# Rotary embedding by exchanging partitions with DMAs in place of a second product with swapped weights

**Profiler page.** One profiled execution on the slowest core, in us unless ns is written; L12 is line 12 of the kernel. 1 busy time (PEld: TensorE's weight loads), 2 busy tenths in 40 slices (PEclk: granted clock), 3 DMA queues, 4 the chain that ended last, 5 costly groups with the idle time before them and its releaser, 6 DMA issues.

```text
span 1461.3 us, 24139 instructions
## 1 busy us (share of the span) xinstructions
PE 1106.8 (76%) x7135; PEld 811.5 (56%) x7194; DVE 842.7 (58%) x2165; ACT 583.6 (40%) x2252; POOL 735.9 (50%) x988
## 2 busy tenths in 40 slices
PE   3999898996268936999999959988888884498300
PEld 2666666664257734776777646665566653377300
DVE  3878888885124334666666447788888762134121
ACT  0554554454034413555555506444445441244100
POOL 1235666655765135555553122355656556561375
PEclk9999999999579967999999979999999995699755
DMA  5677776656134310111111001231311111243222
GB/s 150 141 173 177 179 178 148 146 127 138 44 98 131 91 44 24 30 31 31 32 33 21 15 8 27 73 84 50 86 39 41 42 32 51 73 134 106 71 62 55
DMA packets 110956, 117.42 MB, mean 80 GB/s; under 512 B 16368, under 2 KB 96368, under 8 KB 110832
## 3 DMA queue, kind: packets, MB, share of 16 engines
q1 hardware_dynamic: 86608, 57.91, 14.9%
q10 hardware_dynamic: 12960, 34.87, 11.4%
q0 software_dynamic: 11264, 23.09, 5.8%
HBM read 57.82 MB, written 58.00 MB: 79 GB/s over the span
## 4 chain that ended last, share of the span: by engine, by line
PE 40%; POOL 13%; issue 10%; DVE 5%; POOLq 2%; DMA 1%; ACT 1%; ACTq 0%; DVEq 0%
PE ps L807 6%; PE ps L870 6%; PE ps L768 6%; PE ps L786 5%; POOL shared L1627 4%; PE ps L889 4%; PE ps L682 3%; POOLq L456 2%; PE ps L741 2%; POOL qT L1442 2%; PE ps L881 2%; PE ps L860 2%; PE ps L708 2%; PE ps L802 2%; POOL routed L1533 2%
## 5 line engine op out<-in xcount | busy, mean ns | idle before, releaser
L1306 ACT ACTIVATE prob<-ps,shift 128x128 f32<-128x128 f32 (+1 forms) x768 | 311.8, 420 | 155.9 <-DVE shift L1045 154.7
L1042 DVE TENSOR_REDUCE top<-ps 128x4 f32<-128x512 f32 (+1 forms) x192 | 183.2, 954 | 67.5 <-PE ps L741 26.6
L1442 POOL TENSOR_TENSOR qT<-rot_a,rot_b 128x256 f32<-128x256 f32 x128 | 93.1, 727 | 212.1 <-DVE rot_b L1002 211.1
L1328 ACT ACTIVATE yraw<-ps 128x256 f32<-128x256 f32 (+1 forms) x192 | 66.1, 345 | 310.9 <-PE ps L802 219.3
L1050 DVE COPY pT<-ps 128x512 f32<-128x512 f32 x192 | 132.1, 688 | 95.6 <-PE ps L786 94.0
L682 PE MATMUL ps<-xT,wf 128*128 128x256 f32 x640 | 170.2, 397 | 10.5 <-DVE pT L1050 7.9
L786 PE MATMUL ps<-tb,prob 128*128 128x128 f32 x1152 | 170.1, 284 | 5.7 <-ACT prob L1306 3.6
L786 PEld LDWEIGHTS ps<-tb,prob 128*128 128x128 f32 x1152 | 124.2, 142 | 68.3 <-issue 61.6
L1306 ACT ACTIVATION_READ_ACCUMULATOR prob<-ps,shift 128x1 f32 x768 | 157.6, 205 | 0.0
L1533 POOL DMA_INDIRECT routed<-row_out,row_at x128 | 130.8, 1022 | 25.0 <-issue 24.0
L682 PEld LDWEIGHTS ps<-xT,wf 128*128 128x128 f32 x640 | 117.6, 195 | 40.2 <-DVE pT L1050 14.2
(11 more groups left out here) (153 smaller groups left out, 1893.3 us busy)
## 6 DMA issues: line engine op xcount, KB each, us to landing
routed<-nothing ACTq DMA_DIRECT2D x16, 2048.0 KB, 12.1
spread<-turned SPq DMA_DIRECT2D x64, 256.0 KB, 4.2
answers<-yraw SPq DMA_DIRECT2D x48, 256.0 KB, 2.3
shared<-in_w_up SPq DMA_DIRECT2D x32, 256.0 KB
qT<-routed SPq DMA_DIRECT2D x96, 64.0 KB, 2.0
shared<-in_w_down SPq DMA_DIRECT2D x32, 128.0 KB
routed<-row_out,row_at POOLq DMA_INDIRECT x128
turned_both<-rT SPq DMA_DIRECT2D x16, 128.0 KB, 3.0
```

The lines of the kernel that those rows point to most:

```text
L1042: dve.tensor_reduce(top1[:, s % 2, :], score_view(L, s, lt), AX.X, ALU.max, negate=True)\
L1306: last = act.activation(prob[:, s % 4, h, 0:keys(lt)], score_view(L, s, lt)[:, h, :], ACT.Exp, bias=shift[:, lt % 2, one:one + 1], accum_o ...
L1442: pool.tensor_tensor(qT[:, par, block_of(L, i), :], rot_a[:, i % 2, :], rot_b[:, i % 2, :], ALU.add)\
```

**Old kernel.**

| | before |
|---|---|
| median of three runs (lowest, highest) | 1464.88 us (1464.24, 1465.74) |
| the profiled execution, its span | 1463.25 us, 1461.3 us |
| mean granted TensorE clock | 0.908 |
| TensorE matmul busy | 1106.8 us (76%) |
| VectorE busy | 842.7 us (58%) |
| ScalarE busy | 583.6 us (40%) |
| GpSimd busy | 735.9 us (50%) |

**Task.**

```python
def _apply_rope(x, sin, cos):
    x1, x2 = (x[..., ::2], x[..., 1::2])
    out = jnp.stack([x1 * cos - x2 * sin, x1 * sin + x2 * cos], axis=-1)
    return out.reshape(x.shape)
...
H, KV, DH = (16, 4, 64)
h = _rmsnorm(x, attn_norm_w)
qkv = h @ qkv_w + qkv_b
q = qkv[..., :H * DH]...          # 16 heads of 64
k = qkv[..., H * DH:H * DH + KV * DH]...   # 4 heads of 64
q = _apply_rope(q, sin, cos)
k = _apply_rope(k, sin, cos)
logits = jnp.einsum('bhqd,bhkd->bhqk', q, k) / math.sqrt(DH)
# window of 128 and causal mask, softmax with a sink, y = attn @ v, projection, then the experts
...
x = x + 0.5 * ffn(layernorm(x)); x = x + attn(layernorm(x)); x = x + 0.5 * ffn(layernorm(x))
```

**Change tried.** In the feed-forward phases one rotary step now takes two blocks, both with the plain weights, so a batch has five such steps (the key pair, then four query pairs) in place of ten. VectorE writes bias plus product times sine into `rot_b` (first thing in the frame, ahead of the row maximum) and times cosine into `rot_a` (behind it). SyncE then issues two DMAs that copy the odd partitions of `rot_b` to the even ones of a new tile `swapped`, and the even to the odd. In the next frame GpSimd adds `rot_a` and `swapped` for both blocks at once, keys too. The signs of the sine table are turned. SyncE issues the second half of the normaliser's way (`spread_rows`) a frame after the first (`store_rows`). The swapped weights and biases are no longer loaded.

```diff
+                def swap_pairs(b, i):
+
+                    r = L.ropes * b + i
+                    sp.wait_ge(*S.at("sine_ready", r + 1))
+                    for n in range(2):
+                        sp.dma_start(swapped[n:P:2, r % 2, :], rot_b[1 - n:P:2, r % 2, :])\
+                            .then_inc(S[f"swapped{r % 2}"], 16)
...
                     for f, frame in enumerate(L.plan):
+                        if L.ffn:
+                            for kk, lt in at_slot(frame, [4 * lt + 7 for lt in range(4)]):
+                                spread_rows(kk, lt)
+                        for b, i, use in ropes_of(L, frame.steps):
+                            swap_pairs(b, i)
                         for kk, lt in at_slot(frame, [4 * lt + 6 for lt in range(4)]):
-                            spread_rows(kk, lt)
+                            store_rows(kk, lt)
+                            if not L.ffn:
+                                spread_rows(kk, lt)
...
                         if L.ffn:
-                            blk = block_of(L, i)
-                            pair = wf[:, W_QK + blk * P:], wf[:, W_SWAP + blk * P:]
+                            at = W_QK + block_of(i) * P
+                            pair = wf[:, at:], wf[:, at + P:]
...
+                def rotated(b, i, misc, to, angle, ready):
+
+                    r = L.ropes * b + i
+                    if i >= 2:
+                        dve.wait_ge(*S.at("q_ready" if i > 2 else "k_ready", G * b + i - 2 if i > 2 else b + 1))
+                    elif later(b):
+                        dve.wait_ge(*S.at("q_ready", G * (b - 1) + i + 3))
+                    blk = block_of(i)
+                    for n in range(2):
+                        last = dve.scalar_tensor_tensor(to[:, r % 2, n * T:(n + 1) * T], misc[:, n * T:(n + 1) * T],
+                                                        bias_col[:, blk + n:blk + n + 1], angle, ALU.add, ALU.mult)
+                    last.then_inc(S[ready], 1)
...
                     for frame in L.plan:
-                        take(L, frame.steps[0:1], front_step, tail_step)
+                        early = ropes_of(L, frame.steps[0:1])
+                        for b, i, use in early:
+                            sines(b, i, use)
+                        if not early:
+                            take(L, frame.steps[0:1], front_step, tail_step)
                         if frame.unit(0):
                             k, s = frame.unit(0)
                             row_max(k, s)
+                        for b, i, use in early:
+                            cosines(b, i, use)
...
+                def add_swapped(b, i):
+
+                    r = L.ropes * b + i
+                    pool.wait_ge(*S.at("cosine_ready", r + 1))
+                    pool.wait_ge(*S.at(f"swapped{r % 2}", 32 * (r // 2 + 1)))
+                    if later(b):
+                        pool.wait_ge(*S.at("scores_full", 8 * (b - 1)))
+                    to = qT[:, b % 2, 2 * i - 2:2 * i, :] if i else keyT[:, b % 2, :, :]
+                    pool.tensor_tensor(to.rearrange("p n t -> p (n t)"), rot_a[:, r % 2, :], swapped[:, r % 2, :], ALU.add)\
+                        .then_inc(S["q_ready" if i else "k_ready"], 1)
...
-                    for frame in L.plan:
+                    for f, frame in enumerate(L.plan):
                         for kk, lt in at_slot(frame, [4 * lt + 9 for lt in range(4)]):
                             normalise(kk, lt)
                         for b, par in ahead_at(frame, 2):
                             root(b)
+                        if f:
+                            for b, i, use in ropes_of(L, L.plan[f - 1].steps):
+                                add_swapped(b, i)
...
-            for w in (W_QK, W_SWAP):
-                act.dma_start(wf[:, w + QB * P:w + (QB + KB) * P], ffn_w[:, w + QB * P:w + (QB + KB) * P])\
-                    .then_inc(loaded_first, 16)
...
+            act.dma_start(wf[:, QB * P:(QB + KB) * P], ffn_w[:, QB * P:(QB + KB) * P]).then_inc(loaded_first, 16)
```

More of the change, by code:

```diff
@@ L104, in shape_constants @@
     sign = np.where(dim % 2 == 0, -1.0, 1.0).astype(f32)[:, None]
-    ffn = rotary(angle, DH ** -0.5, sign) + rotary(angle, 1.0, sign)
+    ffn = rotary(angle, DH ** -0.5, -sign) + rotary(angle, 1.0, -sign)
     inv = (f32(1.0) / f32(10000.0) ** (np.arange(0, HD, 2, dtype=f32) / f32(HD))).astype(f32)
@@ L149 @@
     stats=(2, 2), moments=(2, 2), pow_ready=(2, 1), rstd=(1, 1), xn_ready=(2, 0), normed=(2, 2), xT_ready=(1, 1),
-    misc_full=(31, 19), rot_ready=(20, 4), q_ready=(8, 1), kT_ready=(0, 1), k_ready=(2, 4),
+    misc_full=(26, 19), rot_ready=(0, 4), sine_ready=(5, 0), cosine_ready=(5, 0), swapped0=(80, 0), swapped1=(80, 0),
+    q_ready=(4, 1), kT_ready=(0, 1), k_ready=(1, 4),
     v_ready=(2, 2), null_ready=(0, 2), scores_full=(8, 8), rowmax=(8, 8), shift_ready=(8, 8), exp_done=(8, 8),
@@ L170 @@
 FRAME_US, SCORES_US = 5.2, 1.2
-HOLD_US = dict(turn_x=(0.6, 1.0), rope=(1.6, 1.5), value=(0.6, 2.5), null=(0.4, 0.8), weigh=(1.0, 1.0),
+HOLD_US = dict(turn_x=(0.6, 1.0), rope=(1.6, 3.0), value=(0.6, 2.5), null=(0.4, 0.8), weigh=(1.0, 1.0),
                turn_p0=(0.65, 1.5), turn_p1=(0.65, 4.0), turn_r=(0.4, 2.5), project=(2.0, 1.0), turn_h=(0.4, 2.0),
@@ L207, in __init__ @@
         self.ffn, self.signals = ffn, signals
-        self.ropes = QB + KB if ffn else 2
+        self.ropes = 1 + G if ffn else 2
         self.width = DH if ffn else VD
@@ L213, in __init__ @@
         self.lag = lag = 1 if ffn else 2
-        self.blocks = ["k0", "q0", "q1", "k1"] + [f"q{n}" for n in range(2, QB)] if ffn else ["k0", "q0"]
         rope = [("rope", i) for i in range(self.ropes)]
         value = [("value", 0), ("value", 1)]
-        self.front = [("turn_x", 0)] + (rope[:8] + value[:1] + rope[8:] + value[1:] if ffn else
+        self.front = [("turn_x", 0)] + (rope[:4] + value[:1] + rope[4:] + value[1:] if ffn else
                                         rope + value + [("null", 0), ("null", 1)])
-        at = [4, 5, 5, 6, 6, 6, 7, 8, 9, 9, 10, 10, 10] if ffn else [4, 5, 5, 6, 6, 7, 7]
+        at = [4, 5, 6, 7, 8, 9, 9, 10] if ffn else [4, 5, 5, 6, 6, 7, 7]
         self.slots = UNITS + (17 if ffn else 7)
@@ L289, in freed_by @@
         if kind == "rope":
+            if self.ffn:
+                return "cosine_ready", self.ropes * b + arg + 1
             return "rot_ready", 2 * (self.ropes * b + arg) + 2
@@ L333, in build @@
         neg_sink = sb("neg_sink", [P, H])
-        bias_col = sb("bias_col", [P, 2 * (QB + KB)])
+        bias_col = sb("bias_col", [P, QB + KB])
         null_q = sb("null_q", [P, H])
@@ L347, in build @@
         xT = sb("xT", [P, T])
-        rot_a = sb("rot_a", [P, 2, T])
-        rot_b = sb("rot_b", [P, 2, T])
+        rot_a = sb("rot_a", [P, 2, 2 * T])
+        rot_b = sb("rot_b", [P, 2, 2 * T])
+        swapped = sb("swapped", [P, 2, 2 * T])
         qT = sb("qT", [P, 2, QB, T])
@@ L449, in build @@
         moe = [Signals(expert_sems, {s: 0 for s in expert_sems}), Signals(expert_sems, EXPERT_SIGNALS)]
-        LOADS = 15, 12, 3
+        LOADS = 10, 12, 3
         ENGINES = 5
@@ L508, in fetches_at, with block_of, ropes_of @@
                         yield 2 * k + 3, 1, s - 8
[L510 to L516, removed]
+        def block_of(i):
+            return 2 * (i - 1) if i else QB
+        def ropes_of(L, steps):
+            return [(2 * k + ahead, i, use) for k, (ahead, kind, i), use in steps if kind == "rope" and L.ffn]
         def later(b):
@@ L571, in attention, with store_rows @@
                 S = L.signals
-                def spread_rows(k, lt):
+                def swap_pairs(b, i):
[4 more added lines that the diff above has]
+                            .then_inc(S[f"swapped{r % 2}"], 16)
+                def store_rows(k, lt):
                     tile, par = 4 * k + lt, lt % 2
@@ L584, in spread_rows @@
                             .then_inc(S[f"rT_stored{par}"], 16)
+                def spread_rows(k, lt):
+                    tile, par = 4 * k + lt, lt % 2
+                    turn = 2 * k + lt // 2
                     sp.wait_ge(*S.at(f"rT_stored{par}", 16 * (turn + 1)))
@@ L609, in body @@
                     for f, frame in enumerate(L.plan):
+                        if L.ffn:
[3 more added lines that the diff above has]
+                            swap_pairs(b, i)
                         for kk, lt in at_slot(frame, [4 * lt + 6 for lt in range(4)]):
-                            spread_rows(kk, lt)
+                            store_rows(kk, lt)
+                            if not L.ffn:
+                                spread_rows(kk, lt)
                         if L.ffn and 8 <= f < 8 + E:
                             load_experts((f - 8) // 2 * 2, f % 2)
+                if L.ffn:
+                    for i in range(L.ropes):
+                        swap_pairs(0, i)
                 body()
@@ L655, in _ @@
```

(65 more changed lines are left out.)

**After the run.**

| | before | after |
|---|---|---|
| median of eight runs (lowest, highest) | 1464.7 us (1462.87, 1465.74) | 1533.01 us (1526.73, 1536.95) |
| span of the profiled execution | 1461.3 us | 1533.5 us |
| mean granted TensorE clock | 0.908 | 0.868 |

A forecast was written before the change was run, and what follows sets the result against it. TensorE was taken to set the pace in both feed-forward attention stages. From 1464.9 us, 30 (second stage), 5 (first stage) and 2 (smaller first load) were subtracted, giving about 1428 us, range 1398 to 1464.

The forecast's parts named there:

- TensorE sets the pace in both stages, and half of the rotary matmuls goes: Both feed-forward attention stages: TensorE is the limit; halving 640 rotary matmuls removes about 84 us, 42 us each.
- VectorE loses 14 us: Feed-forward attention stages: VectorE drops 32 key additions of 425 ns, 14 us in all.
- About 30 us from the second stage: Second feed-forward attention: about 30 us gained, not the full 42, as VectorE cannot follow; DMA share there 0.20.
- I expect only 5 us from that stage: First feed-forward attention: only 5 us gained, as 10.5 MB of exchange beside blanking raises DMA share from 0.74 to about 0.9.
- The rival named there: First stage: late exchanges cost 4 us in most of 8 batches, VectorE's waits eat second-stage gain: about 1480 us; slower 0.13.
- 2 us from the smaller first load: Start of the kernel: the smaller first load saves 2 us.

**Why the prediction was wrong.**

The prediction said 1428 us, 37 us faster. The kernel took 1533.01 us, 68 us slower, outside the stated range of 1398 to 1464 us.

**The main cause.** In the first feed-forward phase ScalarE issues a transfer of 2 MB every fourth frame, which keeps all 16 DMA engines busy for about 12.3 us. The exchange is the new pair of DMAs that swaps odd and even partitions. An exchange issued meanwhile on SyncE's queue does not move until the transfer is nearly over: from 131 to 137 us of the trace the long transfer's queue moved 98 to 100 packets every 2 us and the exchange's none, and exchanges landed after up to 11.0 us, where the second phase had 2.1 us in the median. GpSimd waits for them ahead of the queries, TensorE for the queries (96.9 us in the phase, 8.3 us before), and in the pause that such a wait of 7.68 us made, its clock fell to 0.50. With the same transfers put ahead of the frames, the phase took 367.3 in place of 477.3 us, and the changed kernel was 51 us faster than the kernel before treated alike (11.0 us of it because that kernel's own phase grew, from 378.6 to 389.6 us). With the same bytes in transfers of 512 KB it took 1450.67 us in place of 1533.01 us. With the exchange left out and the long transfers in place it took 1421.2 us, the phase 373.6 us.

**"TensorE sets the pace in both stages, and half of the rotary matmuls goes": the size right, the pace only in part.** The rotary matmuls went from 170.2 to 90.0 us busy, 80 us against 84 forecast. But for the 40 us removed in each phase, the kernel with the exchange left out was 23.7 us shorter in the second (372.1 to 348.4) and only 5.0 us in the first (378.6 to 373.6). So the 5 us forecast for the first phase were about what it gives with no exchange at all. GpSimd waited 77.2 us there for the normaliser's DMA, which the change issues a frame later, in place of 50.1 us; that this is what held the phase is not shown.

**"VectorE loses 14 us": it did not.** The key additions are gone, but VectorE was busy 275.31 us in the second phase in place of 276.41 us, not 7 us less: its 63 small operations `shift` took 340 ns each in place of 204 ns.

**"About 30 us from the second stage": right in kind, a third of it missing.** The phase gave 15.6 us and the stretch behind it 5.5 us, 21 us in all. Matmul busy time fell by only 22.9 us there (311.37 to 288.49) for the 40 us removed, as the granted clock went from 0.97 to 0.93 (0.94 with the exchange left out), and the exchange itself costs 8.1 us there (356.5 us with it, 348.4 us without).

**"I expect only 5 us from that stage" (the first): the step that failed.** It was +98.7 us. The prediction treated the contention as a matter of throughput: bytes by full rate, 44 us of all engines, a share of 0.74 that becomes 0.9, landing times that "grow". In fact throughput over the phase was not short: the share fell from 0.62 to 0.56, and with the long transfers cut to 512 KB the kernel moved 161 GB/s in place of 132, in 393.3 us in place of 477.3. What counts is how long one transfer holds the engines. The 12.1 us of its landing stood in the row and was not read as the time that any other DMA may have to wait. The kernel before showed such a wait already, in the 8 KB store on SyncE's queue that the normaliser's next DMA waits for:

```profile
119.72 0.33 SPq L581 DMA_DIRECT2D turned<-rT  x1
127.46 1.24 SPq L591 DMA_DIRECT2D spread<-turned  x2
```

Between 90 and 270 us SyncE waited for it 46.2 us in 8 times, up to 7.3 us, against 10.0 us in 8 times, up to 2.5 us, between 950 and 1130 us. A blanking transfer had been issued at 114.47 us, so the store of 119.72 us landed when that one ended. The normaliser hung on it and the queries did not; the exchange put the queries behind the same wait.

With about 4.9 us to a frame before (314.5 us from first to last row maximum, 64 units), 12.1 us are over two frames, and the plan leaves the exchange one.

**The rival named there had the mechanism, but not the size.** It had exchanges that land more than a frame late hold GpSimd, queries and TensorE by 4 us in most of 8 batches, some 32 us. The waits were indeed about 4 us each (96.9 / 23), but 23 were recorded, about three to a batch: five of every eight frames have a rotary step, and every fourth starts a blanking transfer. It also had the second phase lose its gain; 15.6 us of it stayed.

**Clock: not in the sum.** The matmuls that took 276.50 us in the first phase at a granted clock of 0.92, with the long transfers put ahead, took 304.65 us at 0.83 with them between. Those 28 us ate most of the 40 us removed in this phase, which is why matmul busy time there did not fall at all (302.52 before, 304.65 after).

**"2 us from the smaller first load":** the time to the first row maximum fell by 4.5 us (38.4 to 33.9).

The Trainium skill, page "DMA: Bandwidth & Descriptors", section "Queues, rings and completion order", says that a DMA engine takes turns between the queues it has work for, but drains a whole packet of descriptors, typically 9 to 17 and at most 64, before it switches. Here each of 16 engines has 128 KB of a 2 MB transfer, 32 pieces of the 4 KB that the trace's packets average (0.40 MB in 98). From 131 to 137 us alone the long transfer moved 296 of them, an estimated 18 to 19 on each engine, with none of the exchange between. That is above the typical count and below the ceiling; if the pieces of one transfer form one packet, the trace agrees with the rule. That the engines alternated in short turns, it excludes for this case. No run shows where the chip drew the bounds, nor whether the exchange's pieces stood ready in the engines' queues or were made late.

**What to carry to other kernels.**

A DMA's landing time in a quiet phase says nothing about a phase in which another queue has a long transfer in flight: read the landings by stage, and take the longest transfer's landing as the wait that any handshake through a DMA may meet. Before a DMA goes into a chain that compute waits for within a frame, cut background transfers into pieces shorter than the slack, and expect a rest: the pieces of 512 KB left 14.7 us of the 98.7 us in the first phase. Look for a small transfer in the same phase whose landing is already late; it shows the wait before the change is built. A change that trades TensorE work for latency is paid twice if the pauses lower TensorE's clock.

**What was unexpected of the hardware.**

SyncE's issue itself slowed where exchanges stood behind a long transfer: issuing one half of the exchange took 597 ns in the median and 2687 ns at most in the first phase (1272 ns at most in the second), and the store of 8 KB took 2.52 us to issue at 136.25 us, where it took 0.34 us at 1031.94 us. The long transfer alone does not do it. The 16 stores of the first phase took 335 ns at most to issue in the kernel before and in the changed kernel without its exchange, under the same transfers of 2 MB, and 1678 ns in the median in the changed kernel.

Taking DMA traffic away from the kernel before made its first phase longer: 389.6 us with the blanking ahead, against 378.6 us. VectorE's 16 products `ranks` took 2032 ns each in place of 465 ns, 25 us in all (32.5 in place of 7.4). The same group in the kernel before with the blanking ahead, and one case of it in order of time:

```profile
L1108 DVE TENSOR_TENSOR ranks<-picks,rank 128x128 f32<-128x128 f32 x16 | 32.5, 2032 | 0.6
```

```profile
319.23 3.06 DVE L1108 TENSOR_TENSOR ranks<-picks,rank 128x128 f32<-128x128 f32 x1
319.75 2.38 POOL L1555 TENSOR_TENSOR yT<-yraw,spread 128x1024 f32<-128x1024 f32 x1
```

VectorE's small product ends at 322.29 us, just behind GpSimd's long one at 322.13 us. In the kernel before, GpSimd stood idle 50.1 us for the normaliser's DMA ahead of its products, here 11.9 us, so they fell elsewhere. There three other small VectorE groups were the slow ones (`idxf`, `row_at` and `picks`, 24.1 us in place of 10.2 us here), so the four groups together took 11.2 us more, not 25. Nor is it new: in the second phase of the kernel before 12 of the `ranks` products took 2382 ns each. The Trainium skill, page "SBUF — State Buffer", section "SBUF: two separate sides", says that a VectorE instruction with two SBUF inputs and a GpSimd instruction that reads SBUF contend for a shared pair of ports, and that whichever starts first holds the pair for the whole instruction while the other waits. The trace agrees in that one waited for the other's end; it does not in the order, as by the recorded starts the one that waited had started first. That these 11.2 us are what made the stretch 11.0 us longer is argued, not shown: no run moved those products alone, and with the blanking in quarters the kernel before's stretch grew by 9.6 us with the four groups up by only 3.9 us.
